# Attention and mixture-of-experts kernel: new order of work in the prologue, last head pair closed by halves

### Which function is being tuned?

```python
xn = layernorm(x)                                    # (8, 512, 128)
q, k, v = (heads(xn @ W) for W in (Wq, Wk, Wv))      # 16 heads of 64
scores = q @ k.T / 8 + position_bias                 # T5-like buckets of k - q, (16, 512, 512)
attn = heads_joined(softmax(scores) @ v) @ Wo        # Wo (1024, 128)
shared = gelu(xn @ ws1 + bs1) @ ws2 + bs2            # ws1, ws2 (128, 128)
aff = softmax(xn @ Wr + br)                          # 31 experts
vals, idx = top_k(aff, 3)
routed = sum(gate[e] * (gelu(xn @ We1[e] + Be1[e]) @ We2[e] + Be2[e]) for e in experts)
out = x + attn + (shared + routed + xn)
```

### What was edited?

The tokens of batches 0 and 1 are loaded ahead of the bias tables, and the small weights are issued once batch 0 has landed. GpSimd normalises batches 4, 5 and 7, which VectorE (4) and ScalarE (5, 7) did. TensorE starts with 30 small matmuls whose result nobody reads, and makes the bias rows in round 1. The first queries are made in round 7 and the first keys in round 8, into the banks that the token transposes used; the second queries are made in round 9. The subtraction that makes the low part of the tokens moves between the statistics. The two waits of ScalarE for stored shared outputs are apart, four batches each, and mixers and strips are loaded at other places of the SyncE queue. The last pair of the last batch has a close of its own, `end_phase`, which works in two halves of the queries, and its Be2 product comes with pair 5.

```diff
@@ -194,11 +194,11 @@
         dve_step, var_ready, sd_ready, xn_stored = sem("dve_step"), sem("var_ready"), sem("sd_ready"), sem("xn_stored")
-        shift_ready, dve_normalised, act_normalised = map(sem, ("shift_ready", "dve_normalised", "act_normalised"))
+        shift_ready, dve_normalised, act_normalised, pool_normalised = map(sem, ("shift_ready", "dve_normalised", "act_normalised", "pool_normalised"))
         pro_turned, pro_copied, hidden_ready, hidden_done = sem("pro_turned"), sem("pro_copied"), sem("hidden_ready"), sem("hidden_done")
         split_high, split_low = sem("split_high"), sem("split_low")
-        shared_projected, shared_done, shared_stored = sem("shared_projected"), sem("shared_done"), sem("shared_stored")
+        shared_projected, shared_done, shared_stored = sem("shared_projected"), sem("shared_done"), [sem(f"shared_stored{a}") for a in range(2)]
         shifted_ready, exp_done, chosen_ready, routed = sem("shifted_ready"), sem("exp_done"), sem("chosen_ready"), sem("routed")
@@ -243,6 +243,16 @@
+        END = B * HP - 1
+        def queries_of(part):
+            return slice(part * S // 2, (part + 1) * S // 2)
+        def tiles_of(part):
+            return slice(part * QT // 2, (part + 1) * QT // 2)
         def half_of(a):
@@ -266,7 +276,8 @@
         GROUPED = (range(0, 2), range(2, B))
-        BY_DVE, BY_ACT = (2, 4), (0, 1, 3, 5, 6, 7)
+        BY_DVE, BY_ACT, BY_POOL = (2,), (0, 1, 3, 6), (4, 5, 7)
+        WARM_UPS = 30
         TOP_LATE = 2
@@ -280,7 +291,7 @@
                 sp.dma_start(x_all[:, c * QT:(c + 1) * QT, :], x[c].rearrange("(t p) d -> p t d", p=P)).then_inc(x_loaded[c], 16)
-                if c == 0:
+                if c == 1:
                     sp.dma_start(table_sb[:, :], table).then_inc(tables_loaded, 16)
@@ -295,17 +306,20 @@
             load_strips(0, 4)
-            for dst, src in mixers:
-                sp.dma_start(dst, src).then_inc(mixers_loaded, 16)
             sp.wait_ge(dve_normalised, len(BY_DVE))
             sp.wait_ge(act_normalised, len(BY_ACT))
+            sp.wait_ge(pool_normalised, len(BY_POOL))
             for a in range(2):
                 sp.dma_start(xn_dram[a * NT // 2:(a + 1) * NT // 2].rearrange("t p d -> p t d"), xn_half[a]).then_inc(xn_stored, 16)
-            load_strips(4, 8)
             for c in range(B):
                 sp.wait_ge(shared_done, c + 1)
-                sp.dma_start(shared_dram[c], shared_pro[c]).then_inc(shared_stored, 16)
-                load_strips(B + c, B + c + 1)
+                sp.dma_start(shared_dram[c], shared_pro[c]).then_inc(shared_stored[c // 4], 16)
+                if c == 3:
+                    for dst, src in mixers:
+                        sp.dma_start(dst, src).then_inc(mixers_loaded, 16)
+                if c == 5:
+                    load_strips(4, 6)
+            load_strips(6, H)
@@ -329,7 +343,8 @@
                 sp.dma_start(blank[a], zeros[:, 0:ZERO_ROWS * D]).then_inc(slots_zeroed, 16)
-            sp.wait_ge(shared_stored, 16 * B)
+            for a in range(2):
+                sp.wait_ge(shared_stored[a], 16 * B // 2)
             store_gates(0, 1)
@@ -376,6 +391,11 @@
+            for c in BY_POOL:
+                pool.wait_ge(shift_ready, len(GROUPED))
+                for t in range(c * QT, (c + 1) * QT):
+                    last = g.tensor_scalar(xn_tile(t), x_all[:, t, :], small["rstd"][:, t:t + 1], small["shift"][:, t:t + 1], ALU.mult, ALU.add)
+                last.then_inc(pool_normalised, 1)
             pool.wait_ge(masks_ready, MASKS)
@@ -478,11 +498,11 @@
-            def low_queries(p, parity):
+            def low_queries(p, parity, source=proj_bank[0]):
                 dve.wait_ge(q_high_ready, cnt(p + 1))
                     own = half_of(a)
-                    last = w.scalar_tensor_tensor(reversed_rows(q_low[own, parity, a, :]), tiles(proj_bank[0][own, :]), -SCALE,
+                    last = w.scalar_tensor_tensor(reversed_rows(q_low[own, parity, a, :]), tiles(source[own, :]), -SCALE,
                                                   reversed_rows(q_own[own, :].bitcast(F32)), ALU.mult, ALU.subtract)
@@ -492,9 +512,9 @@
-            def low_keys(p, parity, a):
+            def low_keys(p, parity, a, source=proj_bank[1]):
                 dve.wait_ge(k_high_ready, cnt(2 * p + a + 1))
-                w.tensor_tensor(keys[half_of(1 - a), parity, a, :], proj_bank[1][half_of(a), :], keys[half_of(a), parity, a, :].bitcast(F32),
+                w.tensor_tensor(keys[half_of(1 - a), parity, a, :], source[half_of(a), :], keys[half_of(a), parity, a, :].bitcast(F32),
                                 ALU.subtract).then_inc(k_ready, 1)
@@ -683,15 +703,11 @@
                         copy_values(i + 1, 0)
-                    if m == TOKENS_AT + 1 and not last:
-                        low_tokens(i + 1)
                     if k == 0 and follows:
                         spread_out(p - 1, 1 - parity)
-                    if begins and m == 1:
-                        low_queries(1, 1)
-                    if begins and m in (2, 3):
-                        copy_values(0, m - 2, 3 - m)
+                    if begins and m in (1, 2):
+                        copy_values(0, m - 1, 2 - m)
                     if begins and m in (4, 7):
@@ -703,7 +719,9 @@
                             low_keys(p + 1, 1 - parity, b)
-                    if k == 7 and follows:
+                    if m == TOKENS_AT + 1 and not last:
+                        low_tokens(i + 1)
+                    if k == (7 if pair_after else 6) and follows:
                         context(p - 1, 1 - parity)
@@ -721,6 +739,28 @@
                 w.tensor_copy(ye[:, g % YE_RING, :], bank[4 + g % 2][:, :]).then_inc(ye_ready, 1)
+            def end_phase():
+                invert(END, 1)
+                spread_out(END, 1)
+                dve.wait_ge(shares_turned, cnt(END + 1))
+                w.tensor_copy(shares[:, :], proj_bank[0][:, :]).then_inc(shares_ready, 1)
+                dve.wait_ge(shares_ready, cnt(END + 1))
+                dve.wait_ge(mixed, cnt(END - 1))
+                for part in range(2):
+                    dve.wait_ge(attended, cnt(2 * END + 1 + part))
+                    w.tensor_tensor(ctxT[:, 1, queries_of(part)], ctx_bank[:, queries_of(part)], shares[:, queries_of(part)], ALU.mult).then_inc(ctx_ready, 1)
+                dve.wait_ge(mixed, cnt(END + 1))
+                dve.wait_ge(att_turned, cnt(B - 1))
+                dve.wait_ge(shared_loaded, dma(B))
+                for part in range(2):
+                    w.tensor_tensor(attT[:, queries_of(part)], att_bank[:, queries_of(part)], shared[:, queries_of(part)], ALU.add).then_inc(att_ready, 1)
+                dve.wait_ge(rest_ready, cnt(B))
+                dve.wait_ge(out_stored, dma(B - 1 - EARLY))
+                for part in range(2):
+                    dve.wait_ge(att_turned, cnt(B + part))
+                    w.tensor_tensor(o[:, tiles_of(part), :], turn_bank[part][:, 0:S // 2].rearrange("p (t d) -> p t d", d=D), rest[:, tiles_of(part), :], ALU.add).then_inc(o_ready, 1)
@@ -748,6 +788,9 @@
                         last = w.bn_aggr(mv[:, t, :], stats[:, t, :])
+                    if c == 4:
+                        dve.wait_ge(xnT_high, cnt(1))
+                        w.tensor_tensor(xnT[:, LOW, :], xnT_pro[0], xnT[:, HIGH, :].bitcast(F32), ALU.subtract).then_inc(xnT_ready, 1)
                 settle(last)
@@ -765,8 +808,6 @@
             dve.wait_ge(masks_ready, MASKS)
-            dve.wait_ge(xnT_high, cnt(1))
-            w.tensor_tensor(xnT[:, LOW, :], xnT_pro[0], xnT[:, HIGH, :].bitcast(F32), ALU.subtract).then_inc(xnT_ready, 1)
             for c in range(B):
@@ -775,11 +816,14 @@
                     w.tensor_tensor(wx[:, LOW, :], raw[k], wx[:, HIGH, :].bitcast(F32), ALU.subtract).then_inc(split_low, 1)
-            dve.wait_ge(lows_cleared, 1)
-            low_queries(0, 0)
+                if c == B - 2:
+                    dve.wait_ge(lows_cleared, 1)
+                    low_queries(0, 0, turn_bank[0])
+                    for a in range(2):
+                        double_queries(0, 0, a)
             for a in range(2):
-                double_queries(0, 0, a)
-                low_keys(0, 0, a)
+                low_keys(0, 0, a, turn_bank[1])
+            low_queries(1, 1)
             dve.wait_ge(xn_stored, 32)
@@ -794,7 +838,7 @@
             attend(B - 1, False, False, True)
-            close_phase(B - 1, False)
+            end_phase()
@@ -805,15 +849,15 @@
-            def high_queries(p):
+            def high_queries(p, source=proj_bank[0]):
                 act.wait_ge(q_projected, cnt(p + 1))
                 act.wait_ge(q_ready, cnt(2 * p))
-                a_.activation(reversed_rows(q_own[:, :]), tiles(proj_bank[0][:, :]), ACT.Copy, scale=-SCALE).then_inc(q_high_ready, 1)
-            def high_keys(p, parity, a):
```

(107 more changed lines are left out.)

### What does the profiler show before the change?

The page is one execution under the profiler, slowest core; times in us unless marked ns, Lnnn a source line. Parts: engine busy times, 40 slices in busy tenths (PEclk is TensorE's granted clock), DMA queues, the critical chain, the costliest instruction groups (busy, mean ns, idle before and its releaser), DMA issues.

```text
span 1147.9 us, 22538 instructions
## 1 busy us (share of the span) xinstructions
PE 1093.5 (95%) x6997; PEld 785.8 (68%) x6997; DVE 866.6 (75%) x2705; ACT 876.3 (76%) x2033; POOL 306.9 (27%) x342
## 2 busy tenths in 40 slices
PE   5879999999899999989999999999999999999997
PEld 2566666777679977656776767666776777677764
DVE  6688997777755588877877777778777777778773
ACT  4866877788856688777887878877887778887884
POOL 2200047777011166770610042002400070002000
PEclk9999999999999999999999999999999999999999
DMA  7690002214167721110200010000100020000000
GB/s 224 225 413 23 1 29 68 89 65 157 42 179 218 212 72 54 47 51 8 67 10 1 1 54 25 1 1 24 54 1 1 21 57 1 1 1 22 1 1 10
DMA packets 67698, 72.71 MB, mean 63 GB/s; under 512 B 6465, under 2 KB 55392, under 8 KB 67456
## 3 DMA queue, kind: packets, MB, share of 16 engines
q1 hardware_dynamic: 38000, 37.68, 10.0%
q0 software_dynamic: 8224, 19.41, 5.7%
q10 hardware_dynamic: 21360, 14.21, 4.0%
HBM read 41.34 MB, written 29.93 MB: 62 GB/s over the span
## 4 chain that ended last, share of the span: by engine, by line
PE 85%; DVE 6%; issue 4%; DMA 2%; ACT 2%; SPq 0%; DVEq 0%; ACTq 0%
PE bank L1109 20%; PE bank L1089 19%; PE bank L1180 9%; PE bank L1179 9%; PE bank L1120 6%; PE bank L1012 4%; PE bank L1014 4%; PE bank L1013 3%; PE bank L1258 3%; PE bank L1266 2%; PE bank L1096 2%; DVE ctxT L513 2%; PE bank L1249 1%; DMA shared_outputs<-arena 1%; PE bank L1119 1%
## 5 line engine op out<-in xcount | busy, mean ns | idle before, releaser
L848 ACT ACTIVATE arena<-arena,zmin 128x512 f32<-128x512 f32 x512 | 371.4, 725 | 140.5 <-DVE zmin L669 135.3
L669 DVE CUSTOM_DVE_ANT_0 arena<-bank,strip 128x512 f32<-128x512 f32 x512 | 350.7, 688 | 105.8 <-issue 95.1
L823 ACT COPY arena<-bank 128x512 f32<-128x512 f32 x512 | 294.4, 576 | 64.9 <-PE bank L1089 58.2
L1089 PE MATMUL bank<-mirror,arena 128*128 128x128 f32 x2048 | 315.1, 277 | 13.0 <-ACT arena L823 12.9
L1089 PEld LDWEIGHTS bank<-mirror,arena 128*128 128x128 f32 x2048 | 241.2, 140 | 121.7 <-ACT arena L848 40.3
L1179 PE MATMUL bank<-keys,q_high 128*128 128x512 f32 x512 | 247.4, 483 | 4.7 <-DVE zmin L669 3.1
L1109 PE MATMUL bank<-arena 128*64 128x256 f32 x2048 | 248.8, 385 | 1.3 <-DVE arena L536 1.3
L1109 PEld LDWEIGHTS bank<-arena 128*64 128x64 f32 x2048 | 136.0, 136 | 103.8 <-issue 42.0
L1180 PE MATMUL bank<-keys,q_low 128*128 128x512 f32 x512 | 202.7, 396 | 0.0
L441 POOL TENSOR_TENSOR xin_rest<-xr,xin_rest 128x512 f32<-128x512 f32 x8 | 10.2, 1281 | 414.2 <-DVE o L529 414.2
L1179 PEld LDWEIGHTS bank<-keys,q_high 128*128 128x128 f32 x512 | 96.9, 189 | 29.9 <-issue 20.8
(11 more groups left out here) (175 smaller groups left out, 1335.6 us busy)
## 6 DMA issues: line engine op xcount, KB each, us to landing
expert_slots<-picked SPq DMA_DIRECT2D x16, 512.0 KB, 13.1
picked<-expert_slots SPq DMA_DIRECT2D x32, 256.0 KB, 3.2
expert_outputs<-arena ACTq DMA_DIRECT2D x32, 256.0 KB, 3.5
strip<-bias_by_position SPq DMA_DIRECT2D x16, 448.0 KB, 7.7
xr<-normalised POOLq DMA_DIRECT2D x12, 256.0 KB, 3.3
arena<-in_expert_rows_dram ACTq DMA_DIRECT2D x1, 2698.5 KB
arena<-_attn_hidden_states_dram SPq DMA_DIRECT2D x8, 256.0 KB, 6.8
normalised<-arena SPq DMA_DIRECT2D x2, 1024.0 KB, 6.5
```

The source lines that it names most:

```text
L669: w.tensor_tensor_reduce(out=probs[:, m % RING, :], in0=score_bank[m % 2][:, :], in1=strip[:, u, (QT - 1 - qt) * P:(QT - 1 - qt) * P + S], ...
L823: a_.copy(pT[:, half % 2, a, :, m % 2 * P:(m % 2 + 1) * P], turn_bank[m % 2][:, :].rearrange("p (k q) -> p k q", k=QT)).then_inc(pT_ready, 1)
L848: a_.activation(tile, tile, ACT.Exp, bias=zmin[:, k:k + 1], scale=-1.0, accum_out=psums[:, parity, qt, a:a + 1]).then_inc(exped, 1)
L1089: last = T.transpose(turn_bank[m % 2][:, kt * P:(kt + 1) * P], probs[:, m % RING, kt * P:(kt + 1) * P], mirror[:, :])
```

### What were the times without the change?

| | |
|---|---|
| time, median of 3 | 1151.44 us (1148.74 to 1151.47) |
| the profiled execution: time, span | 1149.53 us, 1147.9 us |
| TensorE busy, matmuls | 1093.5 us (95%) |
| VectorE busy | 866.6 us (75%) |
| ScalarE busy | 876.3 us (76%) |
| GpSimd busy | 306.9 us (27%) |
| TensorE in the chain that ended last | 85% |
| DMA | 72.71 MB, mean 63 GB/s |

### What did the forecast say?

The prediction took TensorE as the bound, busy 1093.5 of 1147.9 us. Head 6.5 us and close 4.2 us sum to 10.7 us off 1151.4 us, giving 1140.7 us, range 1135.5 to 1145.5.

### Faster or slower?

The kernel now needs 1.2% less time.

The changed kernel takes 1136.59 us (median of 4 runs, 1135.3 to 1138.38) where the kernel before takes 1150.62 us in the same comparison: a ratio of 0.9883, 95% interval 0.9865 to 0.9901, or 14.0 us less. The forecast was 1140.7 us, 1135.5 to 1145.5.

What follows compares the result with a forecast made beforehand.

Steps and rivals of the forecast that it cites:

- The middle batches: Six batches between head and close: they keep their instructions, so nothing was forecast to move there.
- The close: End of the last pair, after the last exponentials: 4.2 us to be gained, net of 0.4 given back.
- The first half of the contexts: In the close: to run while TensorE waits for the last exponentials, about 1.8 us gained.
- the Be2 product: In the close: one full product to go ahead of the end, 1.1 us gained.
- the overlap by halves: In the close: context, last product, sum, transposes and addition overlap, about 0.35, 0.5 and 0.9 us.
- Warm-ups: In the head: thirty matmuls to speed up the slow first rounds, about 2 us gained if they carry over.
- GpSimd's share: In the head's rounds: GpSimd takes two of ScalarE's six normalisations and one of VectorE's two, 1 us gained.
- The queue and ScalarE's 3.0 us wait for stored outputs: In the head: splitting the wait and moving the strips takes most of it, 1.5 us beyond what starts earlier.
- Keys and queries a round earlier: In the head: earlier keys remove ScalarE and VectorE steps between last round and first score, 1.5 us gained.
- the tokens ahead of the tables: At the start of the head: 0.5 us gained, net of the subtraction put among the statistics.
- The head as a whole: Before and just behind the first scores: all its terms together to gain 6.5 us.
- The way to the slower side: Late GpSimd normalisations, strips holding up the third pair, head losing 6 us against 4 gained: 1153 us; slower 0.02.

### Why the total held and several of its terms did not

The kernel became 14.0 us faster (1136.59 for 1150.62); 10.7 were forecast. Half of the gain, 6.9 us, comes from a line that the forecast did not count at all. What the counted terms brought is the rest, about 7.1 of their 10.7 us. That the total came out near the forecast is luck in part: a gain that nobody had seen made up for terms that fell short.

**The middle batches were taken as untouched: wrong, and this is the main cause of the gain.** The change moves VectorE's subtraction for the next batch's tokens behind the two key subtractions of the same tile, in every batch but the last. That move alone, in the kernel before, brought 6.9 us (1143.69 for 1150.57, ratio 0.9936, interval 0.9920 to 0.9953). The trace before shows VectorE idle for 10.7 us ahead of the seven token subtractions, 1.72 us in the one of batch 6, waiting for a ScalarE copy, with the keys standing behind. After the move it is never idle ahead of a token subtraction, and TensorE, which bounds the kernel, is idle 6.4 instead of 13.0 us ahead of the turning of the probabilities. The instructions of a batch were the same, as the forecast said; their order on an engine that runs them one behind the other was not.

**The close was to bring 4.2 us: mis-sized, it brought about 2.** The close alone took 1147.83 for 1150.57 us (ratio 0.9983), and from the output of batch 6 to the end 109.3 us for 110.4. Two terms failed, and the third was too large. The first half of the contexts was to fill an idle slot for 1.8 us; put back behind the last transposes it cost 0.9 us, because, run early, it holds up the turning of the shares by 1.2 us. And the Be2 product (the 1.1 us for the experts' second bias) was counted as gone, but it moved into a stretch where TensorE is busy: from the output of batch 6 to the last score it took 94.7 us for 93.4. From there to the end it took 14.6 us for 17.0. Of these 2.4 us the Be2 product is 1.1 and the early half 0.9, so for the overlap by halves of all the steps behind, forecast at 1.75 less 0.4, some 0.4 us are left (an estimate, by difference).

**Warm-ups were to bring 2 us: no gain is shown.** Without them the kernel took 1135.23 us, with them 1136.59, and the intervals overlap. Their first score came 1.6 us earlier (48.7 for 50.3), but two profiles without them have it at 50.3 and 49.05 us and two with them at 48.7 and 49.6, so that distance is mostly the spread between profiles. They didn't make round 2 fast: its first hidden product took 1.87 us with them as before, at a granted clock of 0.50 (1.2 GHz). Another profile with the same thirty matmuls has the first four transposes at 1.12 us, where this one has 0.66, so what they do differs from run to run. The Trainium skill has this in "TensorE: Matmul & The Clock Gate", section "What's actually happening": the point at which the clock rises varies between runs of the same kernel. The traces agree with the 0.66 and 1.12 us.

**GpSimd's share was to bring 1 us: its size stays open.** Without it, and without the warm-ups, the kernel took 1138.99 instead of 1135.23 us, and the ranges of the two do not touch. The forecast saw the balance of the rounds; yet the first score came no later (49.9 for 50.3). GpSimd's work does bring the store of the normalised tokens forward, which starts at 30.1 us with it, at 36.4 without, and at 38.6 in the kernel before. But the profiled run lost its time elsewhere: 34.8 us from the first score to the count of the chosen experts for 30.4, in stretches with a granted clock of 0.83, 0.93 and 0.73 where it was 1.00 with GpSimd at work. That is 5.1 us of full clock missing, more than the loss, and TensorE's waits there were nearly the same (the longest between 50 and 60 us is 2.15 us in both). Another 1.6 us were lost at a VectorE cast that ran beside other work of GpSimd in batch 2 (2.88 us for 1.22). Whether giving the work back brings the lower clock about, or only met it, is open: two runs with a mean clock of 0.998 and 0.999 took 1137.6 us, 2.4 more than with GpSimd at work.

**The queue and ScalarE's 3.0 us wait for stored outputs were to bring 1.5 us: right that the wait goes, wrong that the new order alone is what takes it away.** With the queue as before and GpSimd at work there was no wait, with GpSimd's work given back and the new queue there was none, and with both undone, without the warm-ups, ScalarE waited 4.7 us and the kernel took 1141.89 us. Each covers for the other; together they are worth 6.7 us beside the 1135.23 us of the kernel that lacks only the warm-ups (8.7 us if each is held against its own kernel before, 0.9939 and 0.9863). With both undone TensorE stood 3.30 us for the waiting ScalarE's copy where it otherwise stood 0.52, and its granted clock was 0.83 from 50 to 70 us, 3.4 us of full clock missing, where it was 1.00 in the four profiles with GpSimd's share. The wait can't be the whole reason for the clock, which fell in the kernel without GpSimd's share too, where nothing waited for a store. So how the 6.7 us divide between the wait and the clock stays open.

**Keys and queries a round earlier were to bring 1.5 us, and the tokens ahead of the tables 0.5: right in direction, sizes not measured.** The first score moved 4.2 us forward (52.9 to 48.7), and neither edit was undone by itself. With GpSimd's share, the queue and the warm-ups undone, the rest of the head still has its first score 2.2 us earlier (50.7 us) and the tokens of batch 1 turned 1.2 us earlier (162.2 for 163.4), though twice as much full clock was missing in between (3.4 for 1.7 us). At the end of that kernel this can't be seen: 1141.89 us is 7.5 less than its own 1149.36 before, and the two subtractions and the close bring 6.9 and about 2 by themselves.

The head as a whole was forecast at 6.5 us. By the turning of the tokens of batch 1, ahead of the first of the moved subtractions, the changed kernel was 8.1 us earlier (155.3 for 163.4), and 6.6 without the warm-ups (156.8); up to 1.7 of both is granted clock that the kernel before lacked between 60 and 80 us (0.90 and 0.93). So the head's sum was near what the traces show (the times leave it some 5 us, 14.0 less 6.9 and 2), while its terms, as far as they could be told apart, were not.

The way to the slower side, GpSimd late in the rounds and strips short for the third pair, did not come about: the count of the chosen experts, at the end of the second pair, came 8.2 us earlier, and no wait for strips shows behind it.

### What carries over to other kernels?

Look at each wait of an engine off the critical path and ask what ready work stands behind it in the same program: a wait of 1.7 us that repeats in every batch was worth half of a change of this size, for moving two lines. Count work as removed only where the bounding engine is idle at its new place; moved into a busy stretch it costs the same there. Where two edits remove one wait, undo them together as well as singly, since each alone may show nothing. And before a difference between two traces is put down to an edit, lay their granted clocks side by side: here they differed by as much as the effect.

### What did the runs show of the hardware that was not expected?

TensorE's granted clock falls to half in short stretches that differ from run to run, and the differences are as large as those between edits. In the four runs of the kernel with the old queue the mean clock was 1.000, 0.996, 0.987 and 0.987, and the times were 1135.75, 1138.47, 1139.98 and 1140.94 us; without the warm-ups it was 0.999 or more in all four runs, and the times stayed within 1134.48 and 1135.9 us. The mean alone does not order the times, though: the changed kernel has 0.990, 0.994, 0.996 and 1.000 with 1137.31, 1135.3, 1138.38 and 1135.87 us. Where it falls matters, and part of the 0.990 is the stretch between 14 and 27 us, which was as slow in profiles whose column reads 1.00 there (2.05 us for the first two hidden products with and without the warm-ups).

The profile after has such a fall in the middle of the kernel. TensorE had been busy 4.89 of 6 and 0.89 of 2.4 us ahead of it:

```profile
490.00:496.00 6.00, 4.89 (x34) 2.94 (x32) 5.81 (x13) 3.09 (x8) 5.08 (x6) 1.00 0.05 6
496.00:498.40 2.40, 0.89 (x5) 0.69 (x6) 1.75 (x5) 2.35 (x6) 1.33 (x3) 1.00 0.67 203
498.40:502.00 3.60, 3.60 (x13) 2.77 (x13) 1.60 (x6) 2.67 (x8) 2.87 (x3) 0.53 0.23 59
```

That stretch took back the 1.1 us that the moved subtraction had gained there. The kernel without the warm-ups was idle as much in this place (busy 7.57 of 10 us between 490 and 500, 7.38 in the profile after) and its clock stayed at 1.00, so idle time of this size goes with a fall in one run and not in another. Also, the granted clock reads 1.00 in the first 28 us of the kernel before although a hidden product took 1.87 us there and 0.94 us later: early in a trace the durations tell the clock, not the column.
